# GRU work behind the scan's arguments on VectorE, and the reset gate's products first in the steps behind the scan's end

## The chip, the cores and the metric

One core of a Trainium2 chip. The metric is the device time of one execution in microseconds (us); the kernel before takes 1557.27 us, the median of three runs (1555.31 to 1560.11). All times below are us unless ns is written.

## The reference

Two blocks, each an input added to what it feeds. The kernel's first part, `pipeline`, which the change touches, computes three things at once:

```
# 1 scan: T = 256 steps of FitzHugh-Nagumo, each a Runge-Kutta step of four stages, on 4 x 256 values
def derivative(q, p, drive):  dq = q - q**3/3 - p + drive + tanh(q) @ coupling.T + bias
                              dp = 0.08 * (q + 0.7 - 0.8 * p)
q, p = clip(rk4(q, p, x[:, t]));  trace[:, t] = q
# 2 causal attention of 16 heads of 128 on the trace, x2 = x + attention(trace)
# 3 GRU over x2, 256 steps of 4 x 256 values
gi = x2[:, t] @ W_ih + b_ih;  gh = h @ W_hh + b_hh
r = sigmoid(gi_r + gh_r);  z = sigmoid(gi_z + gh_z);  n = tanh(gi_n + r * gh_n)
h = (1 - z) * n + z * h
```

After it comes a mixture of 32 experts with a shared expert on the GRU's output (`moe`), which the change does not touch.

## The kernel before, in words

Every engine runs a list of instructions that the Python loops write out; each list is worked off in its own order, and semaphores join them. The index is k = 4u + s: step u of the scan, stage s of its four. Attention runs behind the scan (it works on a block of 32 steps that is complete, head by head, eight stages a head, from u = 33 to u = 294), and the GRU step v = u - 73 runs beside scan step u. So there are these stretches: the scan alone (u 0 to 32), scan and attention (33 to 72), all three (73 to 255), GRU and attention (256 to 294, the GRU steps v 183 to 221), and the GRU alone (to u = 328). A GRU step at u of 256 or more is called `opened` in the code.

One stage of the scan is a ring through three engines. ScalarE makes tanh of the stage's argument (T16, L509); TensorE multiplies it by the coupling into bank `couple` (four matmuls, L265); VectorE's `argument` (L578, row `U<-bank,U`, after stage 3 `U<-bank,pair`) adds that to a `base` row and writes the next argument (`v_ready`). Meanwhile VectorE prepares the base from the argument it has just written: t1 and t2 (the cubic, L586 and L590, in stage 0 L673 and L679), w (L578) and base (L578, 16 wide). An operation that has nothing to wait for follows the one ahead of it early; one that needs the result ahead of it waits for its end.

VectorE's list in a step with all three, before:
- stage 0: h_hi (L664, the high half of the new GRU state, for TensorE), w0, the clamped state (L671), t1, w1 (which waits for w0 and for the state), t2, the full state hT (L682), base, h_lo (L688), argument 1;
- stage 1: t1, w, t2, base, gpre (L708, the reset and update gates' sums, waits for `rz_done`), in odd steps the maximum nmax of attention (L639), argument 2;
- stage 2: t1, w, t2, base, late (which waits for `rest_done`: TensorE's products of the rests of tanh at fp32 accuracy, eight matmuls at stage 1's end), rn (L731, waits for the new gate's products and for the gates' tanh), argument 3;
- stage 3: s3, the new gate's sum (`gpre<-gru,gi`, L578), t1, y, t2, w, a1 (L759), base, a2 (L765), slow (L769, the clamped slow variable, which w0 of the next step waits for), argument 0 of the next step.

TensorE's list: in stage 0 the coupling, then 16 products of h_hi and 8 of h_lo for the reset and update gates (`rz`); in stage 1 the coupling, 3 small matmuls that put the bias into `nb` (L420), 8 and 4 products for the new gate, attention's part, then the 8 products of the rests; in stages 2 and 3 the coupling and attention's large parts. While attention runs, the GRU's products write 16 copies (64 columns wide) instead of one.

In the opened steps there is no scan. At s = 3 `open_gates` (L400) puts the inputs' gates into `rz` with one fp32 matmul of the identity, 16 columns wide; stage 0 adds the products; ScalarE takes the tanh of both gates at once out of the bank (L515), VectorE goes on with rn, the new gate's sum, ScalarE's tanh (L525), a2, h_hi.

## Time and profile before

| | |
|---|---|
| median of three runs | 1557.27 us |
| the profiled execution | 1553.37 us |
| its span in the profile | 1551.6 us |
| TensorE / VectorE / ScalarE / GpSimd busy | 1300.2 / 1158.4 / 696.4 / 562.5 us |
| last of the scan's 1024 tanh (L509) starts | 1074.9 us |
| last h_hi (L664) starts | 1292.2 us |

The profiled execution is the one all rows come from; what lies between its time and its span (1.8 us) is launch and end. TensorE's busy time counts pipelined matmuls from issue to modelled end, so a share near 100% does not say that it runs at its peak. From 1213.7 to 1319.5 us, a stretch that holds most of the GRU's steps alone, TensorE's granted clock was 0.5, that is 1.2 GHz instead of 2.4; through the steps with all three it was 1.00. Behind the last h_hi come 259 us of the expert part, which do not depend on how the GRU's steps were made.

### The profile page before, as it was taken

Reading aid. Unit: us, or ns where it says so; the run is one execution under the profiler, and the core shown is the slowest. Engines: PE = TensorE matmul, PEld = TensorE weight load, DVE = VectorE, ACT = ScalarE, POOL = GpSimd, SP = SyncE. Lnnn points to the kernel's source line nnn. Section 1 sums busy time; section 2 is a strip of 40 time slices with the busy share of each in tenths; the row PEclk is TensorE's granted clock in tenths of the full one; section 3 lists DMA queues with packets and bytes.
Section 4 is the critical chain, followed back from the end, with each engine's and each line's share of the span. In section 5 each row is a group of like instructions: output and inputs, shape, how many; then the busy total and the mean of one; then the engine's idle time right before and its main releaser. Section 6 shows DMA issues by size and latency. Waiting matters only on the chain. (4 is left out here: it accounts for less than half of the span.)

```text
span 1551.6 us, 67139 instructions
## 1 busy us (share of the span) xinstructions
PE 1300.2 (84%) x22706; PEld 1053.9 (68%) x22706; DVE 1158.4 (75%) x9218; ACT 696.4 (45%) x3852; POOL 562.5 (36%) x2385
## 2 busy tenths in 40 slices
PE   2234877799999999999999999999999877798960
PEld 1223655688888788888888888888888775355640
DVE  7998888899989989998998999898333443523323
ACT  2233455555555555555555655565444213112320
POOL 4444444444444444444444444443000000430016
PEclk9999799999999999999999999999999655899985
DMA  5000222222222222222222222222232002116864
GB/s 205 1 2 12 64 79 68 74 80 80 73 71 79 76 69 74 74 76 67 77 80 65 80 69 76 70 74 80 79 91 65 3 2 90 60 55 202 259 184 119
DMA packets 86382, 124.33 MB, mean 80 GB/s; under 512 B 16608, under 2 KB 59424, under 8 KB 85408
## 3 DMA queue, kind: packets, MB, share of 16 engines
q1 hardware_dynamic: 82976, 111.74, 24.0%
q0 software_dynamic: 3072, 8.39, 1.7%
q8 instruction: 179, 2.93, 0.8%
q14 instruction: 155, 1.27, 0.3%
HBM read 98.05 MB, written 13.63 MB: 72 GB/s over the span
## 5 line engine op out<-in xcount | busy, mean ns | idle before, releaser
L509 ACT ACTIVATE T<-U 128x8 f16<-128x8 f32 x1024 | 214.2, 209 | 482.4 <-DVE U L578 481.8
L265 PE MATMUL bank<-T,C_hi 128*128 128x4 f16 (+1 forms) x4096 | 267.8, 173 | 148.0 <-ACT T L509 141.1
L265 PEld LDWEIGHTS bank<-T,C_hi 128*128 128x128 f16 x4096 | 188.7, 99 | 237.8 <-ACT T L509 191.7
L278 PE MATMUL bank<-h_hi,Whh_lo 128*128 128x64 f16 (+1 forms) x3072 | 252.3, 189 | 23.9 <-DVE h_hi L664 23.9
L278 PE MATMUL bank<-h_hi,Whh_hi 128*128 128x64 f16 (+1 forms) x3072 | 252.7, 189 | 0.0
L278 PEld LDWEIGHTS bank<-h_hi,Whh_lo 128*128 128x128 bf16 x3072 | 204.1, 98 | 29.2 <-DVE h_hi L664 29.1
L278 PEld LDWEIGHTS bank<-h_hi,Whh_hi 128*128 128x128 f16 x3072 | 205.5, 98 | 0.4
L520 ACT ACTIVATE T<-U 128x8 f32<-128x8 f32 x1024 | 197.1, 192 | 0.0
L278 PE MATMUL bank<-h_lo,Whh_hi 128*128 128x64 bf16 (+1 forms) x3072 | 174.9, 189 | 1.8 <-DVE h_lo L688 1.7
L578 DVE SCALAR_TENSOR_TENSOR U<-pair 128x16 f32<-128x16 f32 x768 | 134.4, 175 | 20.5
L586 DVE SCALAR_TENSOR_TENSOR t<-U 128x8 f32<-128x8 f32 x768 | 135.3, 176 | 18.3 <-DVE U L578 0.6
L578 DVE SCALAR_TENSOR_TENSOR U<-bank,U 128x8 f32<-128x8 f32 x768 | 124.5, 162 | 16.4 <-PE bank L265 8.4
L590 DVE SCALAR_TENSOR_TENSOR pair<-t,U 128x16 f32<-128x16 f32 x768 | 133.6, 174 | 0.1
L278 PEld LDWEIGHTS bank<-h_lo,Whh_hi 128*128 128x128 f16 x3072 | 126.0, 98 | 5.6 <-DVE h_lo L688 3.3
L535 POOL TENSOR_TENSOR left<-T 128x32 f32<-128x32 f32 x257 | 66.8, 260 | 172.7 <-ACT T L520 163.9
L558 POOL TENSOR_TENSOR S<-pair,U 128x16 f32<-128x16 f32 x256 | 57.5, 225 | 181.5 <-DVE U L578 181.5
L731 DVE SCALAR_TENSOR_TENSOR gru<-gate,bank 128x8 f32<-128x8 f32 x256 | 40.3, 158 | 96.8 <-PE bank L278 86.1
L543 POOL TENSOR_TENSOR ring<-ring 128x8 f32<-128x8 f32 x256 | 52.3, 204 | 137.1 <-DVE ring L671 137.1
L326 PE MATMUL bank<-qT,wbuf 128*128 128x128 f32 x512 | 91.7, 303 | 0.0
L334 PE MATMUL bank<-wbuf,qT 128*128 128x128 f32 x512 | 89.1, 298 | 0.0
L295 PE MATMUL bank<-qT,wbuf 128*128 128x128 f32 x512 | 89.1, 298 | 0.0
L375 PE MATMUL bank<-atT,wo 128*128 128x128 f32 x512 | 88.9, 296 | 0.0
(199 smaller groups left out, 3461.3 us busy)
## 6 DMA issues: line engine op xcount, KB each, us to landing
wbuf<-in_wqkv SPq DMA_DIRECT2D x128, 384.0 KB, 3.4
wo<-in_wo SPq DMA_DIRECT2D x128, 128.0 KB, 2.2
wgu<-in_wgu SPq DMA_DIRECT2D x32, 352.0 KB, 4.1
V<-vrow SPq DMA_DIRECT2D x512, 16.0 KB, 2.4
wdn<-in_wdn SPq DMA_DIRECT2D x32, 176.0 KB
x_exchange<-V SPq DMA_DIRECT2D x4, 1024.0 KB, 14.3
xe<-x_exchange SPq DMA_DIRECT2D x32, 128.0 KB, 2.6
y_exchange<-y SPq DMA_DIRECT2D x32, 128.0 KB, 3.8
```

Source lines behind the costliest of these rows:

```text
L265: last = mm(copies[:, :, B * mo:B * mo + B], w[:, k, P * mo:P * mo + P], x[:, B * k:B * k + B].unsqueeze(1).broadcast_to((P, r, B)), start ...
L278: last = mm(copies[:, :, at + B * mo:at + B * mo + B], w[:, k, D * g + P * mo:D * g + P * mo + P], x[:, B * k:B * k + B].unsqueeze(1).broa ...
L295: last = mm(psA[:, 0:ROWS], m.wbuf[G % 2][:, 0, h, :], m.qT[j % 2][:, h, :, :], start=(h == 0), stop=(h == DH - 1))
L326: last = mm(k_bank, m.wbuf[G % 2][:, 1, h, :], m.qT[j % 2][:, h, :, :], start=(h == 0), stop=(h == DH - 1), skip_group_check=True)
L334: last = mm(psA[:, 2 * ROWS:2 * ROWS + HD], m.qT[j % 2][:, h, :, :], m.wbuf[G % 2][:, 2, h, :], start=(h == 0), stop=(h == DH - 1))
L375: last = mm(psE[:, ROWS * mo:ROWS * mo + ROWS], m.wo[G % 2][:, P * mo:P * mo + P], m.atT[:], start=(G % NH == 0 and mo == 0), stop=(G % NH ...
L509: f(m.T16[u % 2][:, SLOT[s], :], m.U[:, s, 0, :], ACT.Tanh).then_inc(t16_ready, 1)
L520: full = f(m.T32[u % 2][:, SLOT[s], :], m.U[:, s, 0, :], ACT.Tanh)
L535: tt(m.left[:], m.T32[(u + 1) % 2][:], m.T16[(u + 1) % 2][:], ALU.subtract).then_inc(left_ready, 1)
L578: return stt(out=out, in0=in0, scalar=scalar, in1=in1, op0=ALU.mult, op1=ALU.add)
L586: return step(stt(out=m.t1[:, 0, :], in0=V, scalar=-1.0 / 3.0, in1=V, op0=ALU.mult, op1=ALU.mult))
L590: return step(stt(out=m.t2[:], in0=m.t1[:], scalar=1.0, in1=both(V), op0=ALU.add, op1=ALU.mult))
```

## The change

The GRU's operations on VectorE, and the operation `slow`, are put behind the arguments of the scan; in steps with all three TensorE takes the new gate's products with h_hi into stage 0 and all products with h_lo into stage 1; in the opened steps the order on TensorE is the reset gate, the new gate, the update gate, and the update gate gets a bank of its own (`couple`, free after the scan), an identity matmul of its own and a tanh of its own.

VectorE's list in a step with all three, after (`[..]` marks what stands elsewhere than before):
- stage 0: the clamped state, w0, t1, [h_hi], w1, t2, hT, base, argument 1, [h_lo];
- stage 1: t1, w, t2, base, nmax in odd steps, argument 2;
- stage 2: t1, w, [gpre], t2, [late], base, argument 3;
- stage 3: s3, [rn], t1, y, [the new gate's sum], t2, w, a1, base, argument 0, [slow], [a2].

The diff's core:

```diff
+            def new_hi(v, wide):
+                for piece in range(3):
+                    mm(nb[:, 0:S8], m.ident16[:], m.bhn16[:, piece, :], start=(piece == 0), stop=False, skip_group_check=True)
+                gates(sides(nb[:, 0:wide * S8], wide), ((0, 2),), [m.Whh_lo, m.Whh_hi], m.h_hi, False, False)
...
             def open_gates(v):
...
-                mm(rz[:, 0:2 * S8], m.ident[:], m.gi[v // TW % 2][:, v % TW, 0:2 * S8], start=True, stop=False, skip_group_check=True)
+                mm(rz[:, 0:S8], m.ident[:], m.gi[v // TW % 2][:, v % TW, 0:S8], start=True, stop=False, skip_group_check=True)
+
+                if alone(v):
+                    pe.wait_ge(z_act, alone(v))
+                else:
+                    pe.wait_ge(v_ready, 4 * T + 1)
+                mm(couple[:, 0:S8], m.ident[:], m.gi[v // TW % 2][:, v % TW, S8:2 * S8], start=True, stop=False, skip_group_check=True)
+
+            def steps_alone(v, wide):
+                reset, update, new = (sides(bank[:, 0:wide * S8], wide) for bank in (rz, couple, nb))
+                pe.wait_ge(gate_act, 2 * v)
+                for piece in range(3):
+                    mm(nb[:, 0:S8], m.ident16[:], m.bhn16[:, piece, :], start=(piece == 0), stop=False, skip_group_check=True)
+                pe.wait_ge(h_hi_ready, v + 1)
+                gates(reset, ((0, 0),), [m.Whh_lo, m.Whh_hi], m.h_hi, False, False)
+                pe.wait_ge(h_lo_ready, v + 1)
+                gates(reset, ((0, 0),), [m.Whh_hi], m.h_lo, False, True).then_inc(r_done, 1)
+                gates(new, ((0, 2),), [m.Whh_lo, m.Whh_hi], m.h_hi, False, False)
+                gates(new, ((0, 2),), [m.Whh_hi], m.h_lo, False, True).then_inc(n_done, 1)
+                gates(update, ((0, 1),), [m.Whh_lo, m.Whh_hi], m.h_hi, False, False)
+                gates(update, ((0, 1),), [m.Whh_hi], m.h_lo, False, True).then_inc(z_done, 1)
...
-                if v is not None and s == 0:
+                if v is not None and opened(v) and s == 0:
+                    steps_alone(v, wide)
+                elif v is not None and s == 0:
...
                     pe.wait_ge(h_hi_ready, v + 1)
-                    gates(side, ((0, 0), (S8, 1)), [m.Whh_lo, m.Whh_hi], m.h_hi, not opened(v), False)
+                    gates(side, ((0, 0), (S8, 1)), [m.Whh_lo, m.Whh_hi], m.h_hi, True, False)
+                    new_hi(v, wide)
+                if v is not None and not opened(v) and s == 1:
                     pe.wait_ge(h_lo_ready, v + 1)
-                    gates(side, ((0, 0), (S8, 1)), [m.Whh_hi], m.h_lo, False, True).then_inc(rz_done, 1)
-                if v is not None and s == 1:
-                    side = sides(nb[:, 0:wide * S8], wide)
-                    for piece in range(3):
-                        mm(nb[:, 0:S8], m.ident16[:], m.bhn16[:, piece, :], start=(piece == 0), stop=False, skip_group_check=True)
-                    gates(side, ((0, 2),), [m.Whh_lo, m.Whh_hi], m.h_hi, False, False)
-                    gates(side, ((0, 2),), [m.Whh_hi], m.h_lo, False, True).then_inc(n_done, 1)
+                    gates(sides(rz[:, 0:wide * 2 * S8], wide), ((0, 0), (S8, 1)), [m.Whh_hi], m.h_lo, False, True).then_inc(rz_done, 1)
+                    gates(sides(nb[:, 0:wide * S8], wide), ((0, 2),), [m.Whh_hi], m.h_lo, False, True).then_inc(n_done, 1)
                 if s == 3 and gru_step(u + 1) is not None and opened(gru_step(u + 1)):
...
                     if opened(v):
-                        act.wait_ge(rz_done, v + 1)
-                        f(m.gate[:, 0:2, :].rearrange("p g n -> p (g n)"), rz[:, 0:2 * S8], ACT.Tanh, scale=0.5).then_inc(gate_act, 1)
+                        act.wait_ge(r_done, alone(v) + 1)
+                        f(m.gate[:, 0, :], rz[:, 0:S8], ACT.Tanh, scale=0.5).then_inc(gate_act, 1)
+                        act.wait_ge(z_done, alone(v) + 1)
+                        f(m.gate[:, 1, :], couple[:, 0:S8], ACT.Tanh, scale=0.5).then_inc(z_act, 1)
...
+            def state_rest(u):
+                if 0 <= u - 1 - LAG < T:
+                    dve.wait_ge(h_hi_ready, u - LAG + 1)
                     dve.wait_ge(h_full, u - LAG)
                     tt(pair(m.h_lo), hidden(m, u - LAG), pair(m.h_hi), ALU.subtract).then_inc(h_lo_ready, 1)
...
                 if fhn:
...
                     t2 = cubic(Us[:, 0, :], t1)
-                    after(t2, w)
-                    base = step(fma(U[:, 3, 1:3, :], m.t2[:], DT, m.W[:]))
                 if fhn or u == T:
                     dve.wait_ge(rest_done, u + 1)
                     late = step(fma(m.late[par][:, i, 0, :], rest, DT / 6, m.drive_6[par][:, i, :]))
-                if gru:
-                    dve.wait_ge(n_done, v + 1)
-                    dve.wait_ge(gate_act, 2 * v + 1)
-                    rn = step(stt(out=m.rn[:], in0=m.gate[:, 0, :], scalar=1.0, in1=nb[:, 0:S8], op0=ALU.add, op1=ALU.mult))
-                return base, late, rn
-
-            def stage3(u, v, late, rn):
+                if fhn:
+                    after(t2, w)
+                    base = step(fma(U[:, 3, 1:3, :], m.t2[:], DT, m.W[:]))
...
                 if gru:
+                    dve.wait_ge(n_done, v + 1)
+                    dve.wait_ge(gate_act, 2 * v + 1)
+                    rn = step(stt(out=m.rn[:], in0=m.gate[:, 0, :], scalar=1.0, in1=nb[:, 0:S8], op0=ALU.add, op1=ALU.mult))
+                if fhn:
...
+                if gru:
                     after(rn)
                     if v % TW == 0:
                         dve.wait_ge(gi_sb, 6 * (v // TW) + 6)
                     fma(m.gpre[:, 2, :], m.rn[:], 0.5, m.gi[v // TW % 2][:, v % TW, 2 * S8:3 * S8]).then_inc(gate_pre, 1)
...
                 if gru:
+                    if opened(v):
+                        dve.wait_ge(z_act, alone(v) + 1)
                     if v:
                         dve.wait_ge(h_full, v)
-                    a1 = step(stt(out=pair(m.a1), in0=m.gate[:, 1, :].rearrange("p (h b) -> p h b", h=DH), scalar=1.0, in1=hidden(m, v), op0=ALU.add, op1=ALU.mult))
...
-                if gru:
-                    dve.wait_ge(gate_act, 2 * v + 2)
-                    a2 = step(stt(out=m.a2[:], in0=m.gate[:, 1, :], scalar=1.0, in1=m.gate[:, 2, :], op0=ALU.subtract, op1=ALU.mult))
-                if fhn and u + 1 < T:
-                    after(base)
-                    par, i = ring(u + 1)
-                    slow = step(ts(m.ring[par][:, i, SLOW, :], m.NX[:, 1, :], (CLAMP - PSHIFT) / PSCALE, (-CLAMP - PSHIFT) / PSCALE,
-                                   ALU.min, ALU.max))
...
+            def new_state_part(v):
+                dve.wait_ge(gate_act, 2 * v + 2)
+                return step(stt(out=m.a2[:], in0=m.gate[:, 1, :], scalar=1.0, in1=m.gate[:, 2, :], op0=ALU.subtract, op1=ALU.mult))
...
                     argument(U[:, 0, 0, :], DT / 6, m.NX[:, 0, :], 4 * u + 3)
+                    if u + 1 < T:
+                        par, i = ring(u + 1)
+                        slow = step(ts(m.ring[par][:, i, SLOW, :], m.NX[:, 1, :], (CLAMP - PSHIFT) / PSCALE, (-CLAMP - PSHIFT) / PSCALE,
+                                       ALU.min, ALU.max))
+                if v is not None:
+                    a2 = new_state_part(v)
```

## Rows read from the trace of the kernel before

**Rows 1.** Windows of L509 alone: stretch, us, ScalarE busy (x count), clock, DMA share, GB/s

```profile
12.70:139.10 126.40, 26.70 (x129) 1.00 0.09 38
...
309.60:669.40 359.80, 72.80 (x348) 1.00 0.26 76
```

**Rows 2.** Windows of L664 (h_hi) alone, VectorE busy

```profile
1075.00:1195.90 120.90, 5.67 (x34) 1.00 0.27 79
...
1218.60:1292.60 74.00, 5.33 (x32) 0.50 0.01 2
```

**Rows 3.** Timeline, VectorE, scan alone: start, duration, engine, line, operation, out<-in

```profile
19.77 0.19 DVE L769 TENSOR_SCALAR ring<-pair 128x8 f32<-128x8 f32 x1
19.88 0.15 DVE L578 SCALAR_TENSOR_TENSOR U<-bank,pair 128x8 f32<-128x8 f32 x1
20.00 0.17 DVE L578 SCALAR_TENSOR_TENSOR pair<-ring 128x16 f32<-128x16 f32 x1
...
20.35 0.20 DVE L578 SCALAR_TENSOR_TENSOR pair<-ring,pair 128x8 f32<-128x8 f32 x1
...
20.88 0.17 DVE L578 SCALAR_TENSOR_TENSOR U<-bank,U 128x8 f32<-128x8 f32 x1
```

**Rows 4.** Timeline, VectorE, an even step with all three (u 206)

```profile
865.38 0.15 DVE L578 SCALAR_TENSOR_TENSOR U<-bank,pair 128x8 f32<-128x8 f32 x1
...
865.88 0.20 DVE L578 SCALAR_TENSOR_TENSOR pair<-ring,pair 128x8 f32<-128x8 f32 x1
...
866.43 0.17 DVE L578 SCALAR_TENSOR_TENSOR U<-bank,U 128x8 f32<-128x8 f32 x1
...
867.32 0.15 DVE L578 SCALAR_TENSOR_TENSOR U<-bank,U 128x8 f32<-128x8 f32 x1
...
867.91 0.18 DVE L578 SCALAR_TENSOR_TENSOR U<-pair 128x16 f32<-128x16 f32 x1
868.16 0.17 DVE L578 SCALAR_TENSOR_TENSOR late<-bank,drive 128x8 f32<-128x8 f32 x1
...
868.35 0.17 DVE L578 SCALAR_TENSOR_TENSOR U<-bank,U 128x8 f32<-128x8 f32 x1
...
869.43 0.15 DVE L578 SCALAR_TENSOR_TENSOR U<-bank,pair 128x8 f32<-128x8 f32 x1
```

**Rows 5.** Timeline, TensorE, the same step: the rests' last products

```profile
867.84 0.28 PE L265 MATMUL bank<-rest,C_hi 128*128 128x64 bf16 x4
```

**Rows 6.** Timeline of an odd step (u 143)

```profile
602.04 0.17 DVE L708 TENSOR_TENSOR gpre<-bank,gi 128x16 f32<-128x16 f32 x1
...
602.33 0.15 DVE L578 SCALAR_TENSOR_TENSOR U<-bank,U 128x8 f32<-128x8 f32 x1
...
602.55 0.19 PEld L265 LDWEIGHTS bank<-rest,C_hi 128*128 128x128 f16 x4
```

**Rows 7.** Timeline, GRU and attention (PEld: weight loads)

```profile
1142.03 0.30 PEld L400 LDWEIGHTS bank<-gi,ident 128*128 128x128 f32 x2 [0.20 <-ACT gate L525]
...
1142.03 0.17 DVE L664 SCALAR_TENSOR_TENSOR h_hi<-gru 128x8 f16<-128x8 f32 x1
...
1143.15 0.10 PEld L278 LDWEIGHTS bank<-h_hi,Whh_lo 128*128 128x128 bf16 x1
```

**Rows 8.** Timeline, the GRU alone

```profile
1240.78 0.16 DVE L731 SCALAR_TENSOR_TENSOR gru<-gate,bank 128x8 f32<-128x8 f32 x1 [1.01 <-PE bank L278]
...
1241.18 0.21 ACT L525 ACTIVATE gate<-gpre 128x8 f32<-128x8 f32 x1 [0.56 <-DVE gpre L578]
...
1241.85 0.10 PEld L278 LDWEIGHTS bank<-h_hi,Whh_lo 128*128 128x128 bf16 x1 [0.67 <-DVE h_hi L664]
...
1241.91 0.17 DVE L688 TENSOR_TENSOR h_lo<-hT,h_hi 128x8 bf16<-128x8 f32 x1
...
1242.30 0.35 PE L278 MATMUL bank<-h_lo,Whh_hi 128*128 128x4 bf16 x8
...
1242.75 0.18 ACT L515 ACTIVATE gate<-bank 128x16 f32<-128x16 f32 x1 [1.36 <-PE bank L278]
```

More of the change, by code:

```diff
@@ L660, in stage0 @@
                 now = m.ring[par][:, i, :, :] if u <= T else None
-                base = zc = 0
+                base = 0
+                if u and u <= T:
+                    dve.wait_ge(v_ready, 4 * u + 1)
+                    ts(now[:, STATE, :], U[:, 0, 0, :], CLAMP, -CLAMP, ALU.min, ALU.max).then_inc(state_ready, 1)
+                if fhn:
+                    if u:
+                        after(slow)
+                    w0 = step(fma(m.W[:], both(now[:, SLOW, :]), -DT / 2 * PSCALE, now[:, DRIVE:5:4, :]))
+                    t1 = step(stt(out=m.t1z[:, 0, :], in0=U[:, 0, 0, :], scalar=-1.0 / 3.0, in1=U[:, 0, 0, :], op0=ALU.mult, op1=ALU.mult))
                 if done:
@@ L665, in stage0 @@
                 if fhn:
-                    if u:
-                        after(slow)
-                    w0 = step(fma(m.W[:], both(now[:, SLOW, :]), -DT / 2 * PSCALE, now[:, DRIVE:5:4, :]))
-                if u and u <= T:
-                    dve.wait_ge(v_ready, 4 * u + 1)
-                    ts(now[:, STATE, :], U[:, 0, 0, :], CLAMP, -CLAMP, ALU.min, ALU.max).then_inc(state_ready, 1)
-                if fhn:
-                    t1 = step(stt(out=m.t1z[:, 0, :], in0=U[:, 0, 0, :], scalar=-1.0 / 3.0, in1=U[:, 0, 0, :], op0=ALU.mult, op1=ALU.mult))
                     after(w0)
@@ L703, in stage1, with stage2 @@
                     base = step(fma(U[:, 2, 1:3, :], m.t2[:], DT / 2, m.W[:]))
+                return base
+            def stage2(u, v):
+                fhn, gru = u < T, v is not None
+                par, i = ring(u)
+                base = late = 0
+                if fhn:
+                    Us = U[:, 2, 0:3:2, :]
+                    dve.wait_ge(v_ready, 4 * u + 3)
+                    t1 = square(Us[:, 0, :])
+                    dve.wait_ge(sums, 5 * u + 2)
+                    w = step(fma(m.W[:], both(Us[:, 1, :]), -DT * PSCALE, m.ring[par][:, i, SUM1:5, :]))
                 if gru and not opened(v):
@@ L709, in stage1 @@
                        ).then_inc(gate_pre, 1)
-                return base
-            def stage2(u, v):
-                fhn, gru = u < T, v is not None
-                par, i = ring(u)
-                base = late = rn = 0
-                if fhn:
-                    Us = U[:, 2, 0:3:2, :]
-                    dve.wait_ge(v_ready, 4 * u + 3)
-                    t1 = square(Us[:, 0, :])
-                    dve.wait_ge(sums, 5 * u + 2)
-                    w = step(fma(m.W[:], both(Us[:, 1, :]), -DT * PSCALE, m.ring[par][:, i, SUM1:5, :]))
+                if fhn:
                     t2 = cubic(Us[:, 0, :], t1)
-                    after(t2, w)
-                    base = step(fma(U[:, 3, 1:3, :], m.t2[:], DT, m.W[:]))
                 if fhn or u == T:
@@ L743, in stage3 @@
                 if gru:
+                    dve.wait_ge(n_done, v + 1)
+                    dve.wait_ge(gate_act, 2 * v + 1)
+                    rn = step(stt(out=m.rn[:], in0=m.gate[:, 0, :], scalar=1.0, in1=nb[:, 0:S8], op0=ALU.add, op1=ALU.mult))
+                if fhn:
+                    dve.wait_ge(v_ready, 4 * u + 4)
+                    t1 = square(Us[:, 0, :])
+                    after(s3)
+                    y = step(fma(m.Y[:], both(Us[:, 1, :]), -DT / 6 * PSCALE, m.S3[:]))
+                if gru:
                     after(rn)
@@ L748, in stage3 @@
                 if fhn:
-                    dve.wait_ge(v_ready, 4 * u + 4)
-                    t1 = square(Us[:, 0, :])
-                    after(s3)
-                    y = step(fma(m.Y[:], both(Us[:, 1, :]), -DT / 6 * PSCALE, m.S3[:]))
                     t2 = cubic(Us[:, 0, :], t1)
@@ L756, in stage3 @@
                 if gru:
+                    if opened(v):
+                        dve.wait_ge(z_act, alone(v) + 1)
                     if v:
                         dve.wait_ge(h_full, v)
-                    a1 = step(stt(out=pair(m.a1), in0=m.gate[:, 1, :].rearrange("p (h b) -> p h b", h=DH), scalar=1.0, in1=hidden(m, v), op0=ALU.add, op1=ALU.mult))
+                    step(stt(out=pair(m.a1), in0=m.gate[:, 1, :].rearrange("p (h b) -> p h b", h=DH), scalar=1.0, in1=hidden(m, v), op0=ALU.add, op1=ALU.mult))
                 if fhn:
@@ L790, in _ @@
                     argument(U[:, 2, 0, :], DT / 2, U[:, 2, 1, :], 4 * u + 1)
-                base, late, rn = stage2(u, v)
+                base, late = stage2(u, v)
                 attention(4 * u + 2)
@@ L795, in _ @@
                     argument(U[:, 3, 0, :], DT, U[:, 3, 1, :], 4 * u + 2)
-                base, a2, slow = stage3(u, v, late, rn)
+                base = stage3(u, v, late)
                 attention(4 * u + 3)
```

20 lines of the change are left out of this document (12 added, 8 removed).

## The prediction

> **What bounds the kernel now.** I read the stretches first, by the windows that count one line alone. A scan step is four tanh of L509: with the scan alone 129 of them take 126.4 us, 3.92 us a step; with scan, attention and GRU together 348 take 359.8 us, 4.14 a step [rows 1]. So the GRU and attention lengthen a step by some 0.2 us, and that is all that a better order of their work can win there, over 183 steps. Behind the scan the count goes by h_hi: 3.56 us a step while attention runs (120.9 by 34), 2.31 when the GRU is alone (74.0 by 32), there at a granted clock of 0.50, 1.2 GHz [rows 2].
>
> Next I read timelines of single steps, to see what ends last. In an even step with all three, the arguments start 1.05 (stage 0), 0.89, 1.03 and 1.08 us after one another [rows 4]. In stage 0 VectorE's chain sets the pace: w1 starts 0.50 behind argument 0, argument 1 follows 0.55 behind w1. In stage 2 it is TensorE: the rests' last products end at 867.84 + 0.28 = 868.12, late starts 0.04 behind that, argument 3 0.19 behind late [rows 4, 5]. In an odd step stage 1 is VectorE's: gpre at 602.04, and 0.29 later, with attention's maximum between them, the argument [rows 6]. Behind the scan, in the steps with attention, TensorE's queue is the bound: h_hi ends at 1142.20, its first weights are loaded only at 1143.15, 0.95 later, and TensorE has no idle time ahead of them [rows 7]. With the GRU alone it is a chain through three engines: TensorE had been idle 0.67 us for h_hi [rows 8].
>
> **The change part by part.** An operation of 8 columns that waits for nothing costs its successor less than its duration: slow takes 0.19 and the argument starts 0.11 behind it; the operation behind the argument starts after 0.12 [rows 3]; between late and argument 3 stand 0.19 for late and rn, so 0.08 to 0.10 each [rows 4]. A result is waited for until its end and some 0.03: slow ends at 19.96 and w0 starts at 20.00 [rows 3]. With these two I rewrite each stage.
>
> *Scan alone, 32 steps.* The argument takes the place of slow, 0.11 earlier. Slow then starts 0.08 to 0.11 behind it instead of ahead of it, and w0 waits for slow: slow at 19.85 to 19.88, end 20.04 to 20.07, w0 at 20.08 to 20.10, w1 0.20 behind w0 (its duration and 0.03) at 20.29, where it was 20.35 [rows 3]. So of 0.11 about 0.06 stay: 32 x 0.06 = -2.0 us. In the 39 steps with attention but no GRU the argument also waits for TensorE; I take 0.02, -0.8 us. Bounds for both: -0.11 x 71 = -7.8 and 0.
>
> *All three, 183 steps.* Stage 0: ahead of w1 stand now slow, a2, the state, w0, t1 and h_hi, where four stood. Six at 0.07 to 0.10 with the argument's own 0.08 give w1 at 0.56 instead of 0.50: +0.05 us to argument 1. Stage 1: gpre leaves, -0.09 in odd steps. Stage 2: gpre comes in ahead of t2 (+0.06 to t2, of which 0.02 arrive, since the argument follows rn by 0.1 now and not base), and late now stands ahead of base. That is the point that I weigh most: late waits for TensorE, and base, which never needed late, now waits with it. Argument 3 then comes 0.08 (base behind late) + 0.18 (base) + 0.03 = 0.29 behind late, where it came 0.19 behind: +0.10 wherever the rests end late. Stage 3: a2 and slow leave, rn comes in, -0.03.
> Even steps, second half of these steps: TensorE's list as a whole is the same (three small matmuls and eight products move from stage 1 to stage 0, twelve the other way), so late stays 2.78 behind argument 0 (865.38 to 868.16), whatever VectorE does in stage 0. Then +0.10 - 0.03: +0.08 with rounding. Odd steps: the rests end at 602.55 + 0.19 and the last product's way, about 602.83, 0.50 behind argument 2 [rows 6]; late and base fit in before t2 lets base go, so +0.05 - 0.09 + 0.02 - 0.03 = -0.05. For 96 steps: 48 x 0.08 - 48 x 0.05 = +1.4 us. In the first 87 steps the bound lies between the two and argument 2, gaining in both kinds, runs into late's wait oftener; I take +0.03, the upper middle of the two: +2.6 us. Sum +4.0. Bounds: if late's wait never decides, -0.045 a step, -8; if stage 0 costs 0.12 and late 0.10 everywhere, +0.1, +18. I take the value of the steps read, and keep both ends.
> Of the GRU's own chain in these steps I price nothing: h_hi comes 0.4 later on VectorE but TensorE starts on it behind the coupling, h_lo moves behind argument 1 and its products into stage 1; what covers that is the length of the stage. If the cover is gone, rival 3 is the price. The gates' tanh comes 0.26 later in ScalarE's list ahead of the second tanh (T32), which only GpSimd needs.
>
> One rule speaks against this part. The Trainium skill, "VectorE: DVE Perf Modes", section "The DRAIN you can't avoid", says that the next VectorE operation doesn't start until the one ahead has drained. By it the two operations more ahead of w1 would cost their 0.16 each, 0.32 a step and 59 us over 183 steps. The rows above say otherwise for these small tiles (0.11 apart at a duration of 0.19), so the rows' 0.08 to 0.11 go into the sum.
>
> *The turn from scan to opened steps.* The first identity matmul of the update gate waits for the scan's last argument, ahead of attention's part of that stage: once, +0.6 us (between 0 and 1).
>
> *GRU and attention, 32 steps.* TensorE is the bound and has 0.95 us in hand on h_hi [rows 7], so a shorter GRU chain wins nothing. But the update gate's own identity matmul is one more fp32 matmul. One takes two weight loads; the pair is busy 0.30 at 0.19 for one, so 0.11 apart [rows 7]: +0.22 us a step, 32 x 0.22 = +7.0 us. Bounds: 0, if some wait of TensorE's elsewhere hides it, and 0.30 a step, +9.6. The wait for the update gate's tanh comes well before `open_gates` is reached.
> In the 7 steps behind attention's last heads gain and price meet; 0.
>
> *The GRU alone, 32 steps.* Count from the first weight load T (1241.85). Before: rn 1.23 (1240.78 plus a step of 2.30), tanh of the new gate 1.63 [rows 2, 8]. After: 8 products with h_hi end their issue at 0.21, then TensorE waits for h_lo (1241.91 + 0.17 + 0.05 for the way = 0.28 behind T, where 24 products had covered it), 4 more, then the 12 of the new gate. A product is 0.026 (24 of them and the way of 0.17 from 1241.85 to 1242.65). Ahead of rn stand 24 products where 39 matmuls stood: 1.23 - 15 x 0.026 + 0.07 = 0.91. The new gate's sum and its tanh could follow 0.40 later, 1.31. But ScalarE does the update gate's tanh first: its products' last ends at 0.28 + 28 x 0.026 + 0.17 = 1.18, the tanh starts 0.10 behind (as 1242.75 stands to 1242.65), 1.28, and the new gate's at about 1.39, if it follows by some 0.11 (bounds 0 and its whole 0.18). a1, which now waits for the update gate, still comes ahead of a2. So 1.63 - 1.39 = 0.24, x 32 = -7.7 us. Bounds: -0.17 and -0.32 a step, -5.4 and -10.
>
> **Sum.** -2.0 - 0.8 + 4.0 + 0.6 + 7.0 - 7.7 = +1.1 us on the profiled execution of 1553.37, whose span is 1551.6. The median of the runs is 3.9 us above it; so 1557.3 + 1.1, 1558. What this kernel's measurement can tell from no change is 0.3%, 4.7 us.
>
> **The rivals.**
> 1. *Late's wait does not decide* (faster). The rests end sooner once h_lo's products are few in stage 1, and base starts on t2. For it: in the odd step the rests end only 0.50 behind the argument. Against: in even steps late starts 0.04 behind the rests' end [rows 4, 5]. Then -8 instead of +4: 1546. Chance 0.21.
> 2. *The second identity matmul costs nothing* (faster), because TensorE's gaps between tiles of different shape take it in. Against: there is no idle ahead of the gates' loads [rows 7]. 1558 - 7: 1551. Chance 0.12.
> 3. *The head of a step becomes TensorE's* (slower). h_hi's products start when h_hi has come, 0.49 + 0.15 + 0.05 = 0.69 behind argument 0, and 27 matmuls at 0.03 (four rests take 0.28 with their way of 0.19 [rows 5, 6]) end at 1.50. The next coupling is due about half of the 0.89 between arguments 1 and 2 [rows 4] behind argument 1, by this estimate at 1.10 + 0.45 = 1.55. The hand of 0.05 is all there is: from 0.05 later on, each further hundredth lengthens the step. With 0.12 more, +0.07 in 183 steps: 1571. For it: the margin; the drain rule would push this way too. Against: half of TensorE's starts there are held by attention anyway. Chance 0.19.
> 4. *The GRU alone gains less* (slower): at 1.2 GHz the update gate's identity matmul, which waits for its tanh, gets into the way of the next h_hi, and the gain is 0.08: +5, 1563. Chance 0.08. That would also be the picture if the reset gate's early tanh were not used at all, the change not doing what it says.
>
> **How the numbers follow.** My forecast, no change that can be told, 0.40, with a range of its own of 1553 to 1562. Rivals 1 and 2 are the faster side, 0.33; 3 and 4 the slower, 0.27. The range reaches halfway into rivals 1 and 3: 1546 to 1570.
>
> **What would show it.** In the profile after: argument 0 to argument 1 near 1.10 in steps with all three; base directly behind late, late directly behind the rests' products, argument 3 0.29 behind late; with the scan alone a step 0.06 shorter; behind the scan four loads of L400's kind a step and a step of 3.78 instead of 3.56; h_hi 2.06 apart at the end. It would be wrong if late started long before base, if arguments came 0.82 apart in stage 2, or if the steps behind the scan kept their length.

## The result, and the profile after

The changed kernel takes 1550.61 us in the median of 13 runs (1539.61 to 1563.87), the kernel before 1557.82 in 13 runs beside it; the ratio is 0.9935, 95% interval [0.991, 0.996]. The medians lie 7.2 us apart, the ratio says 10 (6 to 14), above the 0.3% that can be told from no change: faster, where no change was forecast. The execution profiled after took 1539.61 us, span 1537.9.

The page of the kernel after, its span and the engines' busy time. (The lines have moved: the scan's tanh is L536 now, arguments and bases L607, the coupling L268, the GRU's products L281, h_hi L701.)

```profile
span 1537.9 us, 67833 instructions
...
PE 1301.9 (85%) x22852; PEld 1065.5 (69%) x22852; DVE 1131.8 (74%) x9218; ACT 729.6 (47%) x3925; POOL 558.2 (36%) x2385
```

TensorE is as busy as before, and the shares do not show where the gain lies. So I cut all traces at the same events (starts of the scan's tanh and of h_hi) and compare lengths, us:

| stretch | before | after | e1 | e2 | e3 | e4 | e7 | e9 | e12 |
|---|---|---|---|---|---|---|---|---|---|
| scan alone (u 0-32) | 130.3 | 126.7 | 130.2 | 126.8 | 126.7 | 131.8 | 126.4 | 126.6 | 129.5 |
| scan and attention (33-72) | 168.3 | 163.0 | 170.8 | 182.0 | 175.0 | 171.0 | 177.2 | 159.8 | 177.0 |
| all three (73-255) | 763.5 | 758.7 | 763.7 | 759.9 | 752.5 | 781.0 | 756.9 | 752.5 | 765.4 |
| GRU and attention | 119.8 | 127.4 | 127.5 | 119.8 | 127.4 | 119.8 | 119.8 | 119.6 | 127.4 |
| 7 steps behind the last heads | 18.3 | 18.4 | 18.5 | 18.1 | 18.4 | 18.3 | 18.3 | 17.8 | 18.4 |
| GRU alone | 79.2 | 71.7 | 68.9 | 79.9 | 73.4 | 79.3 | 79.9 | 71.8 | 71.8 |

Before to after: -3.6, -5.3, -4.8, +7.6, +0.1, -7.6; start and expert part differ by 0.2. The two stretches of the opened steps cancel as forecast; the gain comes from the three with the scan. How far can single executions be compared? For the stretch with all three, kernels with the same code there give 763.5, 763.7 and 763.2 (before, e1, e5) and 758.7 and 759.9 (after, e2), so about 1 us. The second line is not to be compared so: spells at half the granted clock lie in it. Windows of that stretch, of the kernel before, e2_order and e9_best (us, then busy time of PE, PEld, DVE, ACT, POOL, granted clock, DMA share, GB/s):

```profile
143.10:311.40 168.30, 131.88 (x1652) 104.62 (x1652) 145.18 (x1090) 82.61 (x476) 76.55 (x360) 0.94 0.23 68
```
```profile
139.70:321.70 182.00, 149.59 (x1652) 121.80 (x1652) 138.95 (x1090) 82.91 (x475) 75.78 (x360) 0.85 0.21 63
```
```profile
139.20:298.90 159.70, 124.10 (x1652) 97.19 (x1652) 139.59 (x1089) 82.44 (x475) 76.51 (x360) 1.00 0.24 72
```

The same 1652 matmuls; with the granted clock at 0.85 over the stretch it takes 182.0, at 1.00 159.7. The printed clock does not tell all of it: its record begins only at 153 to 184 us, and in e10_h_lo_ahead the stretch took 169.1 at a printed 0.99, because steps 36 to 41, ahead of the record's start, took 4.95 to 5.41 each; the fp32 weight loads `bank<-atT,wo` took 329 ns in them and 191 ns afterwards. In other executions the same steps, or 53 to 60, or 65 to 67, are slow in this way, and which ones changes from execution to execution. Over the 13 runs of the changed kernel the mean granted clock and the time go together (correlation -0.83), so much of their spread is the clock's.

I therefore compare that stretch step by step. In 26 of its 40 steps TensorE is at full clock both before and after; they are 1.57 us shorter in sum, 0.060 each, which makes -2.4 for 40 steps (an estimate). Even steps fall from 3.79 to 3.72, odd ones only from 3.86 to 3.84. For the rest of the -5.3: of the steps 36 to 71 seven ran slow before and three after. Nor is the stretch with all three quite free of it: after has a spell of 3.4 us there (step 129 took 6.20, 5.00 before), e12 one (step 97), before, e3 and e7 none. Without the steps in spells before to after is -6.3 over 183 steps instead of -4.8. With the lengths as they are the sum is -3.6 - 2.4 - 4.8 + 7.6 + 0.1 - 7.6 = -10.7, beside the -10 of the ratio.

The scan alone, timeline of VectorE after, which answers to [rows 3]:

```profile
53.39 0.17 DVE L607 SCALAR_TENSOR_TENSOR U<-bank,pair 128x8 f32<-128x8 f32 x1
53.47 0.16 DVE L836 TENSOR_SCALAR ring<-pair 128x8 f32<-128x8 f32 x1
53.59 0.17 DVE L693 TENSOR_SCALAR ring<-U 128x8 f32<-128x8 f32 x1
53.67 0.18 DVE L607 SCALAR_TENSOR_TENSOR pair<-ring 128x16 f32<-128x16 f32 x1
53.76 0.16 DVE L698 SCALAR_TENSOR_TENSOR t1z<-U 128x8 f32<-128x8 f32 x1
53.88 0.18 DVE L607 SCALAR_TENSOR_TENSOR pair<-ring,pair 128x8 f32<-128x8 f32 x1
...
54.39 0.17 DVE L607 SCALAR_TENSOR_TENSOR U<-bank,U 128x8 f32<-128x8 f32 x1
```

Argument, slow, state, w0, t1, w1, argument 1. w0 starts 0.28 behind the argument (0.12 before), yet argument 1 comes 1.00 behind it in both: the wait of w0 for slow costs the step nothing, and all of slow's 0.11 is kept.

An even step with all three after (u 206), for [rows 4, 5], VectorE and then TensorE:

```profile
852.82 0.17 DVE L607 SCALAR_TENSOR_TENSOR U<-bank,pair 128x8 f32<-128x8 f32 x1
852.90 0.16 DVE L836 TENSOR_SCALAR ring<-pair 128x8 f32<-128x8 f32 x1
852.98 0.16 DVE L803 SCALAR_TENSOR_TENSOR gru<-gate 128x8 f32<-128x8 f32 x1
853.05 0.17 DVE L693 TENSOR_SCALAR ring<-U 128x8 f32<-128x8 f32 x1
853.12 0.17 DVE L607 SCALAR_TENSOR_TENSOR pair<-ring 128x16 f32<-128x16 f32 x1
853.21 0.16 DVE L698 SCALAR_TENSOR_TENSOR t1z<-U 128x8 f32<-128x8 f32 x1
853.29 0.16 DVE L701 SCALAR_TENSOR_TENSOR h_hi<-gru 128x8 f16<-128x8 f32 x1
853.36 0.17 DVE L607 SCALAR_TENSOR_TENSOR pair<-ring,pair 128x8 f32<-128x8 f32 x1
...
853.89 0.17 DVE L607 SCALAR_TENSOR_TENSOR U<-bank,U 128x8 f32<-128x8 f32 x1
...
855.63 0.17 DVE L607 SCALAR_TENSOR_TENSOR late<-bank,drive 128x8 f32<-128x8 f32 x1 [0.20 <-PE bank L268]
855.71 0.17 DVE L607 SCALAR_TENSOR_TENSOR U<-pair 128x16 f32<-128x16 f32 x1
855.91 0.17 DVE L607 SCALAR_TENSOR_TENSOR U<-bank,U 128x8 f32<-128x8 f32 x1
...
856.93 0.17 DVE L607 SCALAR_TENSOR_TENSOR U<-bank,pair 128x8 f32<-128x8 f32 x1
```
```profile
855.31 0.28 PE L268 MATMUL bank<-rest,C_hi 128*128 128x64 bf16 x4
```

The rests end at 855.59, late starts 0.04 behind, base 0.08 behind late, argument 3 0.28 behind late: the wait is there as forecast, and not in this step alone: late starts 0.04 behind the rests' end in 89 of 91 even steps, before and after, and in 82 of 91 odd steps after, in none before. But w1, the seventh operation behind the argument, starts only 0.54 behind it, argument 1 1.07.

Means over the steps with all three that are whole (u 73 to 254), from tanh to tanh of the scan, us:

| | even: stage 0, 1, 2, 3 | odd: stage 0, 1, 2, 3 |
|---|---|---|
| before | 1.085 0.952 0.980 1.138 | 1.160 1.058 0.871 1.114 |
| after | 1.103 0.947 1.024 1.101 | 1.168 0.968 0.949 1.043 |
| e3_late | 1.102 0.947 0.932 1.143 | 1.169 0.969 0.935 1.036 |
| e7_state | 1.087 0.950 0.984 1.112 | 1.145 1.053 0.871 1.083 |
| e8_gpre | 1.104 0.948 0.951 1.122 | 1.167 0.967 1.044 0.926 |
| e12_no_slow | 1.066 0.941 1.023 1.176 | 1.141 0.967 0.948 1.115 |

GRU and attention after, the update gate's own loads, for [rows 7]; then h_hi's window in the GRU alone, for [rows 2]:

```profile
1143.95 0.30 PEld L408 LDWEIGHTS bank<-gi,ident 128*128 128x128 f32 x2 [0.20 <-issue]
1144.17 0.30 PEld L414 LDWEIGHTS bank<-gi,ident 128*128 128x128 f32 x2
...
1218.60:1284.50 65.90, 4.99 (x30) 0.50 0.07 20
```

The loads come 0.22 apart, and with attention h_hi comes 3.68 to 3.78 apart instead of 3.47 to 3.56. The last of the window's 30 h_hi starts at 1278.7, 60.1 us into it: a step of 2.06 to 2.07.

The GRU alone after, for [rows 8]. The first weights for h_hi are loaded at T = 1231.54:

```profile
1231.54 0.10 PEld L281 LDWEIGHTS bank<-h_hi,Whh_lo 128*128 128x128 bf16 x1
...
1231.89 0.18 PEld L281 LDWEIGHTS bank<-h_lo,Whh_hi 128*128 128x128 f16 x4
...
1232.54 0.16 DVE L775 SCALAR_TENSOR_TENSOR gru<-gate,bank 128x8 f32<-128x8 f32 x1 [0.70 <-PE bank L281]
...
1232.84 0.18 ACT L544 ACTIVATE gate<-bank 128x8 f32<-128x8 f32 x1 [0.40 <-PE bank L281]
1232.94 0.21 ACT L554 ACTIVATE gate<-gpre 128x8 f32<-128x8 f32 x1
```

h_lo's products start at T + 0.35, rn at 1.00, the update gate's tanh at 1.30, the new gate's at 1.40.

### The profile page after: what moved, and what is told of

Its sections match the earlier page's. It is cut to its first block and busy times, and to the rows that moved or that the text cites. A ratio compares the mean times of both kernels' runs of the same rounds, so it can differ in the third digit from the quotient of the medians.

```text
span 1537.9 us, 67833 instructions
## 1 busy us (share of the span) xinstructions
PE 1301.9 (85%) x22852; PEld 1065.5 (69%) x22852; DVE 1131.8 (74%) x9218; ACT 729.6 (47%) x3925; POOL 558.2 (36%) x2385
## 5 line engine op out<-in xcount | busy, mean ns | idle before, releaser
L536 ACT ACTIVATE T<-U 128x8 f16<-128x8 f32 x1024 | 213.8, 209 | 381.7 <-DVE U L607 367.7
L268 PE MATMUL bank<-T,C_hi 128*128 128x4 f16 (+1 forms) x4096 | 265.8, 172 | 145.1 <-ACT T L536 138.5
L268 PEld LDWEIGHTS bank<-T,C_hi 128*128 128x128 f16 x4096 | 186.6, 99 | 227.9 <-ACT T L536 215.2
L281 PE MATMUL bank<-h_hi,Whh_lo 128*128 128x64 f16 (+1 forms) x3072 | 251.9, 189 | 9.8 <-DVE h_hi L701 9.5
L281 PE MATMUL bank<-h_hi,Whh_hi 128*128 128x64 f16 (+1 forms) x3072 | 250.7, 189 | 0.0
L281 PEld LDWEIGHTS bank<-h_hi,Whh_lo 128*128 128x128 bf16 x3072 | 205.0, 98 | 15.7 <-DVE h_hi L701 11.0
L281 PEld LDWEIGHTS bank<-h_hi,Whh_hi 128*128 128x128 f16 x3072 | 209.0, 98 | 0.0
L281 PE MATMUL bank<-h_lo,Whh_hi 128*128 128x64 bf16 (+1 forms) x3072 | 156.4, 189 | 0.0
L607 DVE SCALAR_TENSOR_TENSOR U<-bank,U 128x8 f32<-128x8 f32 x768 | 127.0, 165 | 36.2 <-PE bank L268 10.9
L607 DVE SCALAR_TENSOR_TENSOR U<-pair 128x16 f32<-128x16 f32 x768 | 134.9, 176 | 11.5
L615 DVE SCALAR_TENSOR_TENSOR t<-U 128x8 f32<-128x8 f32 x768 | 131.4, 171 | 12.7 <-issue 0.9
L564 POOL TENSOR_TENSOR left<-T 128x32 f32<-128x32 f32 x257 | 70.7, 275 | 189.1 <-ACT T L549 180.3
L281 PEld LDWEIGHTS bank<-h_lo,Whh_hi 128*128 128x128 f16 x3072 | 119.7, 98 | 2.0
L607 DVE SCALAR_TENSOR_TENSOR pair<-U,pair 128x16 f32<-128x16 f32 x512 | 88.0, 172 | 0.4 <-DVE t L615 0.3
```

The lines of the kernel that those rows point to most:

```text
L268: last = mm(copies[:, :, B * mo:B * mo + B], w[:, k, P * mo:P * mo + P], x[:, B * k:B * k + B].unsqueeze(1).broadcast_to((P, r, B)), start ...
L281: last = mm(copies[:, :, at + B * mo:at + B * mo + B], w[:, k, D * g + P * mo:D * g + P * mo + P], x[:, B * k:B * k + B].unsqueeze(1).broa ...
L536: f(m.T16[u % 2][:, SLOT[s], :], m.U[:, s, 0, :], ACT.Tanh).then_inc(t16_ready, 1)
L564: tt(m.left[:], m.T32[(u + 1) % 2][:], m.T16[(u + 1) % 2][:], ALU.subtract).then_inc(left_ready, 1)
L607: return stt(out=out, in0=in0, scalar=scalar, in1=in1, op0=ALU.mult, op1=ALU.add)
L615: return step(stt(out=m.t1[:, 0, :], in0=V, scalar=-1.0 / 3.0, in1=V, op0=ALU.mult, op1=ALU.mult))
```

## Experiments

**e1_opened** is the kernel before with only the new order of the opened steps (`open_gates`, `steps_alone`, the two tanh, a1's wait). **e2_order** is the other half: the changed kernel, its opened steps as before.

> The kernel before with the opened steps' part of the change alone (reset, new, update gate in this order, a bank, an identity matmul and a tanh of its own for the update gate). Theory A (the forecast's terms for these steps hold, and what was missed lies in the scan's steps): the steps with attention behind the scan +7 us, the GRU alone -7.7, so the time of before, 0 +-2 us. Theory B (the gain of the whole change comes from here, the terms cancelled by chance of one execution): -7 to -10 us. In the profile A wants 3.74 us between h_hi under attention and 2.06 alone.

> The changed kernel with the opened steps as before: only the order of the scan's and the GRU's work in steps up to u 255 is changed. Theory A: the whole gain is here, -10 to -14 us against before, of it 3.6 with the scan alone, 5 with scan and attention, 5 with all three. Theory B: 0 to -3 us.

e1: ratio 0.9989 [0.9954, 1.0023]; e2: 0.9975 [0.9941, 1.0008]. By their times alone e1 fits theory A (0 +-2), but e2 does not reach A's -10 to -14: it is -4 (-9 to +1). What decides is the traces, in which each half gives its own stretches as the changed kernel has them, and the others as before (table). e1: +7.7 with attention, -10.3 alone: the opened steps as a whole give nothing that can be told. Alone they take 1.99 us a step in e1 where the changed kernel has 2.06 (see e6). e2's ratio claims less than its -3.5 with the scan alone and -3.6 with all three, beside the -2.4, would give (-9.5, just outside its interval); its profiled execution had the longest time at half clock of the windows above. That the missing 5 us are the clock's is likely, but not shown.

**e3_late**: the changed kernel with stage 2's list as before in one place.

```diff
-                if fhn or u == T:
-                    dve.wait_ge(rest_done, u + 1)
-                    late = step(fma(...))
                 if fhn:
                     after(t2, w)
                     base = step(fma(U[:, 3, 1:3, :], m.t2[:], DT, m.W[:]))
+                if fhn or u == T:
+                    dve.wait_ge(rest_done, u + 1)
+                    late = step(fma(...))
```

> The changed kernel with late behind base again in stage 2. Theory A (late's wait for TensorE holds base, as forecast, and costs 0.05 to 0.06 us in the steps with all three): stage 2's argument comes 0.05 us sooner, of which stage 3 keeps half, so 4 to 9 us less than the changed kernel. Rival (TensorE's queue takes it back, since stage 3's coupling waits behind attention's part anyway): the time of the changed kernel within 2 us; in the profile the coupling of stage 3 starts later behind its tanh by what stage 2 gains.

Ratio 0.9919 [0.9885, 0.9953], too near to the changed kernel's to tell them apart; the trace does, all three 752.5 against 758.7 (5.1 less where the spell's steps are left out). Even steps: stage 2 falls by 0.092, stage 3 gives 0.042 back, because TensorE is then late for the coupling (median from tanh's end to the coupling's load 0.30 instead of 0.19). Odd steps gain 0.02. So late's wait is a price of the change, 5 to 6 us of it; theory A holds, and the rival's part in it is stage 3's 0.042.

**e4_slow** and **e7_state** take the scan's own moves alone. e4 is the kernel before with slow behind argument 0; e7 is e4 with the clamped state also ahead of w0.

```diff
 # e4
                     argument(U[:, 0, 0, :], DT / 6, m.NX[:, 0, :], 4 * u + 3)
+                    if u + 1 < T:
+                        slow = step(ts(m.ring[par][:, i, SLOW, :], m.NX[:, 1, :], ...))
 # e7, in stage 0, besides
+                if u and u <= T:
+                    ts(now[:, STATE, :], U[:, 0, 0, :], CLAMP, -CLAMP, ...).then_inc(state_ready, 1)
                 if fhn:
                     w0 = step(fma(m.W[:], both(now[:, SLOW, :]), ...))
-                if u and u <= T:
-                    ts(now[:, STATE, :], U[:, 0, 0, :], CLAMP, -CLAMP, ...).then_inc(state_ready, 1)
```

> The kernel before with slow alone moved behind argument 0. Theory A (slow ahead of the argument was the cost, and behind it w0 does not wait longer than before): 0.11 us a step with the scan alone, -3.6 us over 33 steps, about -5 in the steps with attention, and -0.02 to -0.07 a step with all three: -9 to -14 us in all, most of the whole change. Theory B (w0 waits for slow, as forecast): -0.06 a step with the scan alone, -2 us, and within 1 us in the rest, -3 in all.

> The kernel before with slow behind argument 0, and the clamped state ahead of w0 besides; nothing of the GRU is moved. Theory (slow behind the argument pays only if nothing of the next argument's chain stands behind w0's wait for slow, and the state did): stage 0 takes 1.01 us with the scan alone instead of 1.17, a step 3.66 instead of 3.82 with slow alone moved and 3.77 before; with all three 1.03 to 1.06 for stage 0 and -0.03 to -0.06 us a step against before, -9 to -14 us in all. Rival (it is slow's own place that costs): stage 0 stays near 1.17 us.

e4: ratio 1.0148 [1.0109, 1.0186], slower, which neither theory had. Its VectorE in the scan alone:

```profile
54.65 0.17 DVE L578 SCALAR_TENSOR_TENSOR U<-bank,pair 128x8 f32<-128x8 f32 x1
54.73 0.16 DVE L798 TENSOR_SCALAR ring<-pair 128x8 f32<-128x8 f32 x1
54.93 0.17 DVE L578 SCALAR_TENSOR_TENSOR pair<-ring 128x16 f32<-128x16 f32 x1
55.02 0.17 DVE L671 TENSOR_SCALAR ring<-U 128x8 f32<-128x8 f32 x1
...
55.29 0.20 DVE L578 SCALAR_TENSOR_TENSOR pair<-ring,pair 128x8 f32<-128x8 f32 x1
...
55.81 0.17 DVE L578 SCALAR_TENSOR_TENSOR U<-bank,U 128x8 f32<-128x8 f32 x1
```

w0 waits for slow at the same 0.28, and the state, which needs only the argument, stands behind it in the queue: state 0.37, w1 0.64, argument 1 1.16. With the state ahead of w0 it fills that wait, w1 is at 0.49 and the argument at 1.00. e7: ratio 0.9966 [0.9934, 0.9997], about -5 us where -9 to -14 were expected; by the stretches it is -3.9 with the scan alone and -6.6 with all three (756.9). Slow's move alone loses. The state's move alone can be read from e12 below, in the stretch with the scan alone, where no GRU operation runs and late's place changes nothing (126.7 in e3 and after): 129.5, -0.8. Both together give -3.9 there: the gain is in the two together.

**e12_no_slow**: the changed kernel with slow again ahead of argument 0, all else as changed.

```diff
+                if fhn and u + 1 < T:
+                    after(base)
+                    slow = step(ts(m.ring[par][:, i, SLOW, :], m.NX[:, 1, :], ...))
...
                     argument(U[:, 0, 0, :], DT / 6, m.NX[:, 0, :], 4 * u + 3)
-                    if u + 1 < T:
-                        slow = step(ts(...))
```

> The changed kernel with slow ahead of argument 0 again; the GRU's operations, late, gpre and the opened steps as changed. Theory (what wins in the scan's steps is slow's place; the GRU's new places win in stage 1 what gpre and late cost in stage 2): with the scan alone stage 3 back at 1.06 us and a step at 3.75 to 3.77; with all three stage 3 at 1.06 to 1.09 in odd steps instead of 1.016, the two stretches with all three together 763 us, as before the change (763.5) against 758.7 in the changed kernel. Rival (the GRU's places alone win the same, the two gains overlap): 757 to 760 us.

Ratio 1.001 [0.9979, 1.004]: the whole gain is gone. With e7 it makes a square for the stretch with all three: before 763.5, slow and state moved 756.9, all but slow moved 765.4, all moved 758.7. Slow behind the argument is worth -6.6 (with the state) and -6.7. All other moves are worth +1.9 and +1.8; but after and e12 each have a spell at half clock in the stretch, and without its steps they are worth +0.9 and +0.3, which is nothing that single executions can tell. Without late ahead of base they win 4.4 (e3 against e7, both without a spell). What the new order on TensorE gives in these steps, apart from the order on VectorE, was not tried.

**e5_idents**: the kernel before, its identity matmul cut in two of 8 columns in the same bank.

```diff
-                mm(rz[:, 0:2 * S8], m.ident[:], m.gi[v // TW % 2][:, v % TW, 0:2 * S8], start=True, ...)
+                mm(rz[:, 0:S8], m.ident[:], m.gi[v // TW % 2][:, v % TW, 0:S8], start=True, ...)
+                mm(rz[:, S8:2 * S8], m.ident[:], m.gi[v // TW % 2][:, v % TW, S8:2 * S8], start=False, ...)
```

> The kernel before with the opened steps' one identity matmul of 16 columns cut in two of 8 columns into the same bank; products, tanh and their order as before. Theory (what the change costs under attention is the second identity matmul alone, two more fp32 weight loads on a TensorE that is the bound): the 32 steps with attention behind the scan 0.21 us longer each, 3.68 and 3.78 in turn instead of 3.47 and 3.56, +7 us; the GRU alone unchanged at 2.30, since TensorE idles there. Rival (it is the order of the products or the third wait in TensorE's list): 3.47 and 3.56 as before.

One run, 1570.24 us, read from its trace alone: 126.9 us with attention (before 119.8, after 127.4), the GRU alone unchanged at 2.30 a step. Its loads:

```profile
1142.13 0.30 PEld L400 LDWEIGHTS bank<-gi,ident 128*128 128x128 f32 x2 [0.20 <-issue]
1142.35 0.30 PEld L401 LDWEIGHTS bank<-gi,ident 128*128 128x128 f32 x2
```

0.22 apart with no other edit: the second matmul is the whole +7; the 0.5 between 126.9 and 127.4 is about the 0.6 that the forecast gave the turn.

**e6_h_lo**: the changed kernel without the wait that it added ahead of h_lo. **e10_h_lo_ahead**: e6 with h_lo also ahead of argument 1.

```diff
             def state_rest(u):
                 if 0 <= u - 1 - LAG < T:
-                    dve.wait_ge(h_hi_ready, u - LAG + 1)
                     dve.wait_ge(h_full, u - LAG)
```

> The changed kernel with h_lo waiting for the full state alone, as before the change (the change had added a wait for h_hi_ready, which the full state, written behind h_hi on the same engine, implies). Theory (the second wait is an instruction of its own behind the blocked one, starts h_lo 0.07 us later, and in the GRU's steps alone TensorE waits for h_lo): h_hi 1.99 us apart there instead of 2.06, -2.2 us over 32 steps; nothing elsewhere. Rival (what the other order on VectorE costs there is the new gate's sum and a2 standing elsewhere): 2.06 as in the changed kernel.

> The changed kernel with h_lo with one wait, and placed directly behind base ahead of argument 1, as before the change. Theory (in the forecast of stage 0 I left out that h_lo's leaving lets argument 1 follow base's end): stage 0 0.02 to 0.03 us longer in steps with all three, 1.07 instead of 1.045 in the first half. Rival (operations behind one another cost less than I took, and h_lo had lain in the wait for base's end anyway): stage 0 stays at 1.045.

Both are one run each (1547.33 and 1544.12 us), read from the traces. e6, the GRU alone: 1.99 us a step (69.1 against 71.7). VectorE in e6:

```profile
1259.87 0.17 DVE L711 SCALAR_TENSOR_TENSOR hT<-gru 128x8 f32<-128x8 f32 x1
1260.07 0.17 DVE L720 TENSOR_TENSOR h_lo<-hT,h_hi 128x8 bf16<-128x8 f32 x1
```

and in the changed kernel:

```profile
1231.40 0.17 DVE L711 SCALAR_TENSOR_TENSOR hT<-gru 128x8 f32<-128x8 f32 x1
1231.67 0.17 DVE L721 TENSOR_TENSOR h_lo<-hT,h_hi 128x8 bf16<-128x8 f32 x1
```

h_lo 0.20 behind hT, with the second wait 0.27. e10: again 1.99 alone, and with all three 758.0 against 756.9 in e6, about what single executions differ by. h_lo ahead of the argument costs stage 0 nothing that can be told.

**e8_gpre**: e3 with gpre behind t2 in stage 2, not ahead of it.

> The changed kernel with late behind base again, and gpre behind t2 instead of ahead of it. Theory (what the change lengthened stage 2 by in odd steps is gpre ahead of t2, 0.06 us; behind t2 it lies in the time that base waits for t2): in odd steps stage 2 takes 0.84 us instead of 0.90, in even steps the same as with late alone behind base; half to all of 0.06 in 91 steps, -3 to -5 us against the run with late alone moved. Rival (the stage's end is TensorE's): no change of the step, stage 3 takes it back.

Ratio 0.9906 [0.9868, 0.9944], all three 752.2: no gain beyond e3. Odd steps: stage 2 is 0.109 longer than in e3, stage 3 0.110 shorter. ScalarE in such a step (u 143; argument 3 starts at 596.45):

```profile
596.32 0.22 ACT L547 ACTIVATE gate<-gpre 128x16 f32<-128x16 f32 x1 [0.34 <-DVE gpre L753]
596.44 0.19 ACT L549 ACTIVATE T<-U 128x8 f32<-128x8 f32 x1
596.54 0.35 ACT L482 ACTIVATE atT<-bank,bqkv 128x128 f32<-128x128 f32 x1
596.79 0.20 ACT L536 ACTIVATE T<-U 128x8 f16<-128x8 f32 x1
```

The theory's -3 to -5 us did not come. The scan's tanh starts 0.34 behind its argument; for the argument of stage 2 in the same step it was 0.19 (595.58 to 595.77). Three activations stand ahead of it. Stage 3 is shorter by as much, so nothing is lost and nothing won.

**e9_best**: the new order of the opened steps only where the GRU is alone (`ALONE = 222` in place of T - LAG = 183), one identity matmul of 16 columns before that, late behind base, gpre behind t2, h_lo with one wait. **e11_best2**: the same with gpre ahead of t2.

> All that the runs so far point to: the changed kernel, late behind base, gpre behind t2, h_lo with one wait, and the opened steps in the order of before (one identity matmul, reset and update gate together) while attention runs, the new order only from v = 222 on. Terms: -7 us for the steps with attention behind the scan, -2 for the GRU alone, -6 for late, -3 for gpre, so some 18 us less than the changed kernel and 27 less than before, 1530 to 1533. If TensorE takes stage 2's gain back: 1537.

> As the ninth kernel (late behind base, h_lo with one wait, the new order of the opened steps only from v = 222 on), but gpre ahead of t2 as in the change, since behind it ScalarE's tanh of argument 3 came 0.19 us late in odd steps and nothing was won. Theory: the time of the ninth kernel within 3 us, 1535 to 1540 beside 1557 of before, 14 to 18 us less than the changed kernel less 0 to 2; the sum of stages 2 and 3 in odd steps 1.92 us in both.

1535.17 (ratio 0.9862 [0.9805, 0.9919]) and 1536.44 (0.9848 [0.9806, 0.989]): both beat the kernel before and, e9 narrowly (its interval touches the changed kernel's), the changed one; gpre's place makes no difference (752.5 and 753.2 with all three). e9 was expected at 1530 to 1533, 27 less than before; the ratio says 21. Part of what is missing lies at the turn to the new order: the 32 steps alone take 1.99 each as in e6, but the first of the stretch 6.98, where it took 5.23 in the changed kernel. The cause of that stays open.

## Why the prediction was wrong

The time lay in the range and all terms but one had the right sign, but the likeliest case, no change, was not what happened. What failed is the size of the scan's own part: slow's place behind the argument wins about 0.11 us a step with the scan alone and 6.7 us in all with the three together (e12), where the sum let 0.06 stay in the one and nearly nothing in the other. The effects that were to make up for it, late's wait and the second identity matmul, came as forecast. By its steps:

*Scan alone*, -2.0 forecast, -3.6 measured. The step that failed: "of 0.11 about 0.06 stay". Two sizes hid the rest. Slow behind the argument lasts 0.16, not the 0.19 it had ahead of it, so w0 is at 0.28 and w1 at 0.49, where 0.31 and 0.52 were worked out; and argument 1 follows w1 by 0.51, not 0.53.

*Scan and attention*, -0.8 forecast, -2.4 by the steps at full clock. The same step, and I let only a third of it arrive. In even steps 0.07 arrives, in odd ones 0.02: their stage 3 stays at 1.11.

*All three*, +4.0 forecast, -4.8 measured: the term that turned the result. Even steps +0.02 instead of +0.08, odd -0.075 instead of -0.05. For the first 87 steps I took +0.03 a step, the upper middle of my two values, +2.6 us; they gave -3.4. The 96 behind them were to give +1.4 and gave -1.4. Its parts, by the table:
- stage 0: +0.05 forecast, +0.02 even and +0.01 odd measured. This is the first step that failed. I took 0.07 to 0.10 for each operation, it is 0.07 to 0.09 where they stand in a row, and argument 1 follows w1 by 0.53, not 0.55.
- stage 3: -0.03 forecast, -0.04 even and -0.07 odd measured. This is the second. By e12 slow alone takes 0.075 there and costs 0.03 to 0.04 in stage 0; I had the two nearly cancel.
- late ahead of base: right as a mechanism and in size. Argument 3 comes 0.28 behind late in the median, 0.29 forecast, and e3 gives the place alone as 0.092 in stage 2 of even steps. Against before, the mean of that stage grew by only 0.044, since rn's leaving shortens it (0.980 before, 0.932 in e3). In odd steps late waits now too, which I had excluded, at 0.02 a step.
- gpre: leaving stage 1 -0.09 forecast, -0.090 measured; coming into stage 2 of odd steps +0.02 forecast, +0.064 measured in e3, where late does not stand in the way (+0.078 with it). So nearly all of its 0.06 arrives.

One count in it was wrong too: eleven matmuls move to stage 0 of TensorE's list and eight, not twelve, the other way (the four of the new gate with h_lo stood in stage 1 already). The sum did not use it.

The Trainium skill, "VectorE: DVE Perf Modes", section "The DRAIN you can't avoid", would have had each of the operations wait for the one ahead of it, 0.16 each. The rows after have seven of them 0.07 to 0.09 apart at durations of 0.16 to 0.17, so for an operation that nothing holds the measurement is against that reading; the same section adds that an operation that is not held starts earlier, and with this the rows agree.

*GRU and attention* with the turn, +7.6 forecast, +7.6 measured; e5 shows the cause by itself. *7 steps*: 0 and +0.1.

*The GRU alone*, -7.7 forecast, -7.6 measured, 2.06 a step as said. But two errors cancel in it: h_lo's loads were to start at T + 0.28 and start at 0.35, for the added wait (e6: 0.28 and a new gate's tanh at 1.32); and I counted 0.05 too much for the products behind it. Nor is it shown that the update gate's tanh is what the new gate's waits for: rn, forecast at 0.91, comes at 1.00, and the new gate's tanh 0.40 behind it, which is all that its own chain takes; in e6 they stand at 0.93 and 1.32.

The rivals: 1 fell as worded, since late's wait decides; 2 gave 1551, which is what came, but for a reason that fell by e5; 3 did not occur, stage 1 did not grow, with the six operations between the argument and w1; 4 fell. What I lacked was the rival "the scan's own part wins more": all errors in slow's terms lay on one side. I had bounded the terms by -7.8 (71 steps without the GRU) and -8, and taken middle values.

Still open is what decides when the clock falls in the stretch with scan and attention; of its -5.3 some 2.4 are the change's by the steps at full clock.

## What to carry to other kernels

When an operation is moved behind the one that the ring waits for, its start-to-start time (here 0.11) can be won whole, but whoever waits for its result then blocks the queue behind it. Look for an operation that doesn't need the result to fill that wait (here the clamped state: +1.5% without it, -0.3% with it). Count a bundle of moves one by one: here slow and the state made the gain, the reset gate first won 7.6 us and its second identity matmul lost as much again, and late cost 5 to 6 us by its place alone; the kernel with the last two put right takes 1.4 to 1.5% less than before. An operation that waits for another engine should stand behind, not ahead of, the one that doesn't need it.
